# Slot search, token scatters and the first up projection reordered in a two-layer kernel

### What is the reference?

```python
xn = layernorm(x)
dx = depthwise_conv3(xn) - xn
t5 = tanh((xn + dx * maa_x) @ maa_w1)            # five mixes of 32 columns
xw, xk, xv, xr, xg = (xn + dx * (maa[f] + t5[f] @ maa_w2[f]) for f in range(5))
r, k, v, g = xr @ Wr, xk @ Wk, xv @ Wv, silu(xg @ Wg)
w = exp(-exp(time_decay + tanh(xw @ decay_w1) @ decay_w2))
y = scan_forward(r, k, v, w) + scan_backward(r, k, v, w)   # S = w*S + k v, y = r S
y = y * sigmoid(dx @ gate_w + gate_b)
attn = groupnorm(y) * g @ Wo
top2 = top_k(xn @ ffn_Wg, 2)                     # 8 experts, score as weight
ffn = sum(score * ((silu(xn @ W1[e]) * (xn @ W2[e])) @ W3[e]) for e, score in top2)
x = x + attn + ffn                               # the second layer follows
```

### Which lines change?

The slot search moves on VectorE from behind the third mix to behind the second. GpSimd scatters six of the eight rows behind the third mix's subtraction and two behind the fourth's, in place of four and four. On TensorE the turn of the first job's tokens and the first up projection go between the r and the g projections, and on ScalarE the first silu likewise. Two scan pieces, in place of four, run ahead of the first product.

```diff
--- before.py
+++ after.py
@@ -136,7 +136,7 @@
         VR = 3
         STEPS = 2 * NJ
         PIECES = 3 * NG
-        AHEAD, SCAN_STEPS = 4, 28
+        AHEAD, SCAN_STEPS = 2, 28
         pieces_upto = [AHEAD + (PIECES - AHEAD) * s // SCAN_STEPS for s in range(SCAN_STEPS + 1)]
 
         def step_of(piece):
@@ -478,11 +478,11 @@
                 pool.wait_ge(xf_h_made, C2 * i + 2)
                 pool.tensor_tensor(xf_l[i % NX][:, 1], xf[i % NX][:, 1], xf_h[i % NX][:, 1], ALU.subtract).then_inc(xf_l_made[1], 1)
 
-            def scatter_tokens(k):
+            def scatter_tokens(some):
                 pool.wait_ge(routed, 3)
                 pool.wait_ge(xn_made, TT)
                 pool.wait_ge(xg_zeroed, 16 * 2)
-                for t in range(TT):
+                for k, t in some:
                     pool.indirect_dma_start(
                         out=xg_dram, out_offset=bass.IndirectOffsetOnAxis(slot_id[:, k * TT + t:k * TT + t + 1], 0),
                         in_=xn_tok[:, t], in_offset=None).then_inc(scattered, 16)
@@ -515,10 +515,13 @@
             low_dx()
             for what in SPLIT[2:]:
                 low_weight(what)
+            rows = [(k, t) for k in range(2) for t in range(TT)]
             for i in range(len(MIX)):
                 low_mixed(i)
-                if i in (2, 3):
-                    scatter_tokens(i - 2)
+                if i == 2:
+                    scatter_tokens(rows[:6])
+                if i == 3:
+                    scatter_tokens(rows[6:])
             for j in range(E0, NJ):
                 gather_weights(j)
             gather_outputs()
@@ -803,7 +806,7 @@
                 mixed(i)
                 if i == 0:
                     keep_counts()
-                if i == 2:
+                if i == 1:
                     find_slots()
                 if i == 3:
                     low_tw()
@@ -958,9 +961,12 @@
             for n in range(unit_end["k"], unit_end["decay"]):
                 unit(n)
             high_mixed(4)
-            for n in range(unit_end["decay"], NU):
+            for n in range(unit_end["decay"], unit_end["r"]):
                 unit(n)
             copy_xgT(0)
+            silu_of(0)
+            for n in range(unit_end["r"], NU):
+                unit(n)
             def high_ffn1(i):
                 act.wait_ge(stage1_in[i % 2], 16 * (i // 2 + 1))
                 act.activation(FFN1[i][1], stage1[:, i % 2], ACT.Copy).then_inc(ffn1_h_made, 1)
@@ -975,7 +981,7 @@
                                scale=ln_wb[:, 0, c:c + 1]).then_inc(yt_out, 1)
 
             for s in range(STEPS + 2):
-                if s < STEPS:
+                if 0 < s < STEPS:
                     silu_of(s)
                 if s == STEPS - 1:
                     act.wait_ge(yT_ps, 1)
@@ -1184,13 +1190,16 @@
             for n in range(unit_end["v"], unit_end["k"]):
                 unit(n)
             mix(MIXED[8:])
-            for n in range(unit_end["k"], NU):
+            for n in range(unit_end["k"], unit_end["r"]):
                 unit(n)
-            pe.wait_ge(unit_out, NU)
             turn_tokens(0)
+            pe.wait_ge(m_used, C2 * len(MIX))
+            up(0)
+            for n in range(unit_end["r"], NU):
+                unit(n)
             pe.wait_ge(key_sum_made, 1)
             for s in range(STEPS + 2):
-                if s < STEPS:
+                if 0 < s < STEPS:
                     up(s)
                 if s == SCAN_STEPS:
                     sum_keys(NG - 1)
@@ -1206,6 +1215,8 @@
                     turn_tokens(s // 2 + 2)
                 if s >= 2:
                     down(s // 2 - 1, s % 2)
+                if s == 1:
+                    pe.wait_ge(unit_out, NU)
                 if 1 <= s <= STEPS:
                     turn_hidden(s - 1)
                 for n in range(NG - 1):
```

### What does the profiler show before the change?

The page is one execution under the profiler, slowest core; times in us unless marked ns, Lnnn a source line. Parts: engine busy times, 40 slices in busy tenths (PEclk is TensorE's granted clock), DMA queues, the critical chain, the costliest instruction groups (busy, mean ns, idle before and its releaser), DMA issues. The chain is left out here.

```text
span 396.2 us, 5474 instructions; the slowest of 8 cores (385.1 to 396.2 us)
## 1 busy us (share of the span) xinstructions
PE 342.8 (87%) x1928; PEld 207.8 (52%) x1928; DVE 284.3 (72%) x453; ACT 152.9 (39%) x303; POOL 68.1 (17%) x75
## 2 busy tenths in 40 slices
PE   1797648999999999779999670799899999998996
PEld 0422213666666666466665460364444447776675
DVE  4899779999788999978884677479983442194112
ACT  1454343222222222202223540454765662557751
POOL 3373640000001222203310055220000000210000
PEclk9998888999999999969999956599999999999999
DMA  6997769899999999999546822000000000000001
GB/s 157 266 262 243 188 129 236 226 265 328 264 318 278 305 301 315 322 314 309 209 150 209 267 97 76 0 0 2 0 2 2 0 2 0 2 0 2 3 2 55
DMA packets 20860, 60.49 MB, mean 153 GB/s; under 512 B 6416, under 2 KB 11184, under 8 KB 18784
## 3 DMA queue, kind: packets, MB, share of 16 engines
q1 hardware_dynamic: 17616, 42.09, 38.7%
q0 software_dynamic: 2784, 17.70, 13.4%
q10 hardware_dynamic: 432, 0.34, 0.3%
HBM read 54.08 MB, written 6.03 MB: 152 GB/s over the span
## 5 line engine op out<-in xcount | busy, mean ns | idle before, releaser
L1099 PE MATMUL b_bank<-b_up_w,b_xgT 128*128 128x384 f32 (+2 forms) x300 | 81.1, 418 | 0.6 <-ACT b_xgT L896 0.6
L1099 PEld LDWEIGHTS b_bank<-b_up_w,b_xgT 128*128 128x128 f32 x300 | 52.8, 192 | 32.0 <-issue 14.0
L1132 PE MATMUL b_bank<-b_down_w,b_work 128*128 128x256 f32 x180 | 49.0, 402 | 1.2 <-ACT b_work L887 1.2
L880 ACT ACTIVATE b_work<-b_bank 128x384 f32<-128x384 f32 (+1 forms) x30 | 13.9, 464 | 71.3 <-PE b_bank L1099 71.3
L1683 ACT ACTIVATE b_prob<-b_bank 128x384 f32<-128x384 f32 (+1 forms) x72 | 35.4, 542 | 14.5 <-PE b_bank L1865 14.3
L710 DVE TENSOR_TENSOR_SCAN b_fwd<-consts,b_kv 128x512 f32<-128x512 f32 x32 | 38.8, 1213 | 0.0
L712 DVE TENSOR_TENSOR_SCAN b_bwd<-b_kv,consts 128x511 f32<-128x511 f32 x32 | 38.3, 1196 | 0.0
L1132 PEld LDWEIGHTS b_bank<-b_down_w,b_work 128*128 128x128 f32 x180 | 31.5, 194 | 10.3 <-issue 5.8
L1017 PE MATMUL b_bank<-b_work 128*128 128x512 f16 x66 | 21.7, 491 | 11.1 <-ACT consts L927 6.2
L1762 PE MATMUL b_bank<-b_xh,ffn 128*128 128x512 f16 x96 | 30.4, 379 | 0.0
L1861 PE MATMUL b_bank<-b_qT,b_kz 96*128 96x192 f16 (+4 forms) x128 | 27.3, 273 | 2.2 <-ACT b_prob L1683 2.0
(11 more groups left out here) (256 smaller groups left out, 579.8 us busy)
## 6 DMA issues: line engine op xcount, KB each, us to landing
b_up_w<-in_ffn_up SPq DMA_DIRECT2D x8, 1408.0 KB, 11.9
b_v_rep<-scratch_v SPq DMA_DIRECT2D x128, 64.0 KB
b_down_w<-in_ffn_down SPq DMA_DIRECT2D x8, 768.0 KB, 13.6
b_v_rep<-in_ffn_up SPq DMA_DIRECT2D x4, 768.0 KB, 6.2
b_xg<-scratch_xg SPq DMA_DIRECT2D x15, 128.0 KB, 8.6
scratch_yg<-b_work SPq DMA_DIRECT2D x15, 128.0 KB
scratch_xg<-b_bwd SPq DMA_DIRECT2D x1, 1536.0 KB, 11.4
ffn<-in_ffn_down SPq DMA_DIRECT2D x1, 1536.0 KB
```

Source lines behind the costliest of these rows:

```text
L1099: ins = pe.matmul(ps[:, to:to + size], xgT[:, j % 2, c], up_w[:, j % NW, c, first:first + size], start=c == 0, stop=c == C2 - 1)
L1132: ins = pe.matmul(bank[6][:, 0:D], hidT[0:size, j % 2, m], down_w[0:size, j % NW, m], start=m == 0, stop=m == HT0 - 1)
```

### What were the times without the change?

| what | us |
|---|---|
| median of 3 runs | 401.45 |
| lowest and highest of them | 396.41, 417.43 |
| profiled execution, own time | 397.96 |
| its span on the slowest core (core 4) | 396.2 |
| spans of the 8 cores | 385.1 to 396.2 |
| TensorE matmuls busy | 342.8 (87%) |
| VectorE busy | 284.3 (72%) |
| ScalarE busy | 152.9 (39%) |
| GpSimd busy | 68.1 (17%) |

### What was predicted before the run?

The prediction took TensorE as about full from 65 to 200 us, so only the expert loop's start counted: +2.7 us on 397.96 us, with the timed median a little above the profiled execution, gave 402.5 us, range 395 to 410.

### Faster or slower?

The kernel now needs 2.1% more time.

The changed kernel took 406.2 us (median of 5 runs, 402.21 to 407.17), where the kernel before took 401.45 us. The ratio is 1.0213, with a 95% interval of 1.017 to 1.0256: slower by about 2%. The interval holds a slowdown of 2% itself, but not an unchanged time. The ratio is not that of the medians, because it leaves out executions, two of the five before, in which the cores of a die ran at a lower clock. The profiled execution took 402.21 us, its span on the slowest core (core 3) is 400.5 us, and the eight spans run from 393.4 to 400.5 us, mean 397.5, where the mean before was 391.5. It was the fastest of the five runs of the changed kernel, so its timeline shows less of the slowdown than the median run had.

The account below looks back on a forecast made before the run.

Parts of the forecast that it names:

- The subtraction ahead of the scatters: GpSimd, before the expert loop: third mix's subtraction ends near 44.3 us, first scatter starts near 44.4, not 41.68: 2.7 us later.
- What follows for the loop's start: Start of the expert loop: last scatter ends near 56.8 us, not 54.09; the whole kernel gains 2.7 us from this.
- The up projection between r and g: TensorE, first up projection (2.82 us) ahead of the g pair (4.86 us): second still waits for both, nothing gained.
- Two scan pieces in place of four: VectorE, scans ahead of the first product: fewer pieces free that product but leave the same work for later; nothing counted.
- The prediction's way to slower: Expert loop: weight loads restart late, scans lose their head start, TensorE stalls some 8 us, 411 us; slower by over 2% 0.16.

### Why was the prediction wrong?

The prediction was 402.5 us, no change. The time, 406.2 us, lies inside its range of 395 to 410 us, but the kernel is slower: ratio 1.0213, 1.017 to 1.0256. The main cause, by the timelines, is that the expert loop gets going later: TensorE reached the gathered tokens of job 12 (of 15) 4.1 us later in the mean of the cores, and the loop ended 5.1 us later. The prediction counted 2.7 us for the late start and nothing for the scan pieces; both terms were too small.

- The subtraction ahead of the scatters. The prediction said that moving the slot search ahead of the third mix makes the scatters later, since GpSimd subtracts that mix's low half first: first scatter near 44.4 us, last one ended near 56.8 us. On the slowest core it was 44.70 and 56.83 us, with GpSimd idle for 6.86 us, the last 4.9 us of it with the slots ready. The order held, but the close agreement is partly luck, as the slowest core is another one: in the mean of the cores the last scatter ended 2.0 us later (55.9 against 53.9), not 2.7.
- What follows for the loop's start. The prediction took the scatters' 2.7 us for the whole delay. This term was mis-sized. With the slot search and the scatters moved and nothing else, the second up projection came 3.7 us later (70.7 against 67.0 us), the loop ended 4.3 us later, and the ratio was 1.0065. There the last scatter was issued 2.2 us later, but its landing, for which ScalarE's eviction of r from the matmul banks waits, came 3.2 us later (59.9 against 56.7 us), and the g matmuls behind it took 4.5 us, not 3.8. Why the landing slipped by 1.0 us more than the issue stays open. The prediction also left out a second limit close behind: ScalarE rounds the third mix before it evicts v, so v was stored at 43.79 us and not at 38.68, and the token loads stand on the sync queue behind the 24 loads that bring v back for the scans. In the changed kernel that queue was done 0.9 to 2.6 us before the scatters landed, so it did not set the start. But with the scatters made 4.2 us sooner the second up projection gained only 0.8 us, and with 16 of those 24 loads moved behind the token loads as well it gained 7.9 us (that kernel still took 1.019, as VectorE then waited for the loads moved back).
- The up projection between r and g. The prediction counted nothing gained. That held for the time: alone, this part measured 0.9994. The way there was not the predicted one. On the slowest core the first up projection took 5.38 us and not 2.82, at a granted clock of 0.51, which is the level of 1.2 GHz, after 5.47 us in which TensorE waited for the tokens. The g matmuls behind it took 2.75 us, where those of the kernel before took 4.86 us at a granted clock of 0.56: the work at the lower clock was another, and the two together took 8.1 us, not 7.7. The stretch of the changed kernel, core 3 (us; busy time and count of TensorE, its weight loads, VectorE, ScalarE, GpSimd; granted clock; DMA share; GB/s):

```profile
63.00:69.20 6.20, 5.63 (x11) 2.77 (x10) 4.28 (x4) 1.67 (x2) 0.00 (x0) 0.51 0.96 260
```

  The Trainium skill, "TensorE: Matmul & The Clock Gate", Part 1, says that the throttled clock is the default and that activity releases it; the traces agree, with 0.51 behind the wait and 2.82 us for the same work where filler matmuls took the place of the wait.
- Two scan pieces in place of four. This step failed outright: the prediction said that it "leaves the same VectorE work for later", and put nothing for it in the sum. Alone it measured 1.006, with the loop ending 4.8 us later. The loss stands in a wait for tokens. The loads of v are issued in steps that the program works out from the scan pieces, and with two pieces eight of them come between a 1536 KB weight load and the token load of job 12. TensorE reached that tile at 164.3 us in the mean, and turned it at 171.1 us; before, at 164.6 and 165.3 us, with 1.6 to 3.3 us of waiting on most cores one tile later. The page before showed the place: TensorE is at 7 tenths in slices 16 and 17, counted from 0 (158 to 178 us), where the prediction read it as about full from 65 to 200 us. With the weight load moved behind the last token load, the wait at that tile is gone with two pieces (but for 0.4 us on one core) and with four; the ratios are 0.9851 (0.9732 to 0.9971) and 0.9878 (0.9812 to 0.9944), too wide to tell whether two pieces still cost something.

How the change's own time divides between the two is settled only in part. By the timelines, one execution of each kernel, most of it is the late start: of the 5.1 us at the loop's end 4.1 were lost before TensorE reached job 12's tokens, and 1.0 us behind that, where it waited 3.6 us for them but hardly for the next tile (3.9 us for both, 2.9 before). The two causes overlap there: moving the slot search and the scatters alone ended the loop 4.3 us later and two pieces alone 4.8, the whole change only 5.1. The timed runs point the other way: the parts alone add up to 1.2%, the whole to 2.1%; the uncertainties of the parts taken together (0.7%) reach just into the interval of the whole, 1.7 to 2.6%. The change with four pieces again, 1.0042 to 1.0288, was too uncertain to tell. That the token load is late by its place behind the large load and the loads of v is read from issue times and landings; moving the large load takes away its traffic in that stretch as well, and the two were not tried apart.

The prediction's way to slower (late weight loads and scans, some 8 us of stalls in the loop, 411 us) looked for a longer loop, but the loop from the second up projection on was at most 1.4 us longer (155.4 against 154.0 us), and its long wait was for a token tile, not for weights or scans.

### What carries over to other kernels?

When a step moves ahead of another in an in-order program, follow everything that the step put back still feeds, on every engine and in every transfer queue, and not only the thing that was wanted sooner. A constant that sets a schedule also sets the order in which transfers are issued: compare the queue's order before and after. A small load that an engine waits for soon should not stand behind a bulk load that is needed much later; here moving the bulk load was worth 1.2% in the kernel before (ratio 0.9878, 0.9812 to 0.9944).

### What did the runs show of the hardware?

In the kernel before, on its slowest core, a 128 KB token load landed in 2.3 us near the loop's start and took 26.5 us behind the 1536 KB load on the same queue, with the DMA share at 1.02 from 135 to 175 us. The Trainium skill, "DMA: Bandwidth & Descriptors", section "Queues, rings and completion order", says that each DMA engine takes the descriptors of one ring in ring order. The traces fit this: the token load landed 3.7 to 4.4 us after the large load it was issued behind, and 11.7 to 14.4 us after it with eight loads of 64 KB between the two. With the large load moved behind the last token load, the landings seen on the slowest cores between 138 and 180 us were 9.9 us (two scan pieces ahead) and 15.8 to 16.3 us (four). That the order and not the traffic makes the difference is not shown by these runs.

The sync engine took 12.3 us to issue 24 loads of 64 KB, 0.51 us each. The Trainium skill, "DMA: Bandwidth & Descriptors", section "Issuing engines are not separate DMA queues", calls the time to initiate a transfer usually small beside the transfer. For one load the traces agree: 0.51 us to issue, and 8.7 us (median, with two scan pieces ahead) from issue to landing. In a row the issuing adds up: with three scatters issued earlier, the first token load was issued 0.04 or 0.05 us behind the last of the 24 on every core, so it was held by the issuing and not by the scatters.
